# First unit's row scores issued one per stack tile without unread matmuls, and like layers joined in one block with counting semaphores

## What was changed

All semaphores become `Signal`s, which carry a base, so that a stage of the same name in the same block takes the same semaphores and counts on from where it stood. Nearly all lines of the diff are `then_inc(sem, n)` becoming `then_inc(*sem.up(n))`, and `wait_ge(sem, n)` becoming `wait_ge(*sem.at(n))`; they are left out.

In `project_heads` the job 3's projection is issued after the second stack tile; one row-score group follows each stack tile from the seventh on; the 20 `spin` matmuls go; VectorE's order moves; the v evacuations move between stack tiles. `self_attention` waits on `project_heads`' semaphores in place of the barrier, loses its first 2 `spin` matmuls, and joins after one group of unit 1. Layer 0's projection and self-attention share a block (its next stage begins a new one), and in layer 2 all four layers and the stages ahead of them are one block.

```diff
 class Signal:
+    def at(self, n):
+        return self.sem, self.base + n
+    def up(self, n):
+        self.count += n
+        return self.sem, n
+    def again(self):
+        return Signal(self.sem, self.base + self.count)
...
 def project_heads(...)
-    first_key_stack = NC
+    first_group = NC + 2
+    SHARED = {1: (1, 3), 2: (5, 7)}
...
+            for t in range(3):
+                project(t)
             for t, (i, b) in enumerate(jobs):
                 pe.wait_ge(low_ready, t + 1)
...
                     if n >= 2:
                         emptied(pe, n - 2)
-                    if t >= 2:
-                        spin(core, 1, stack_bank(n))
                     nc.tensor.matmul(stack_bank(n), core.pick[:, 2 * i, c, :], core.high[:, i, half], ...)
                     nc.tensor.matmul(stack_bank(n), core.pick[:, 2 * i + 1, c, :], core.low[:, i, half], ...)
-                    if t >= 2 and c % 2 == 1:
-                        for g in ((t - 2) * NC + c - 1, (t - 2) * NC + c):
-                            if g == 0:
-                                emptied(pe, 0)
-                                emptied(pe, first_key_stack)
-                            elif g == 1:
-                                pe.wait_ge(low_ready, 4)
-                            else:
-                                pe.wait_ge(max_ready, g - 1)
-                            if g >= 2:
-                                for k in range(2):
-                                    spin(core, 1, row_banks(g)[:, k, :])
-                            row_scores(core, 0, g, row_banks(g)).then_inc(rows_ready, 1)
+                    if n == 1:
+                        project(3)
+                    g = n - first_group
+                    if 0 <= g < GROUPS:
+                        if g == 0:
+                            heads.unit_in(pe, 0)
+                        elif g == 1:
+                            pe.wait_ge(low_ready, 4)
+                        else:
+                            pe.wait_ge(max_ready, g - 1)
+                        row_scores(core, 0, g, row_banks(g)).then_inc(rows_ready, 1)
...
-            for t in range(3):
-                if turned:
+            for t in range(len(jobs)):
+                if turned and t + 1 < len(jobs):
                     rotate(t + 1)
+                if t == len(jobs) - 1:
+                    dve.wait_ge(rows_ready, 1)
+                    row_maxima(core, 0, 0, row_banks(0)).then_inc(max_ready, 1)
                 low(t)
-            for n in range(2 * NC):
-                if by_vector(n):
-                    evacuate(dve, n)
-            low(3)
-            for n in range(2 * NC, len(jobs) * NC):
-                g = n - 2 * NC
-                if by_vector(n):
-                    evacuate(dve, n)
+                for n in SHARED.get(t, ()):
+                    if by_vector(n):
+                        evacuate(dve, n)
+            for g in range(1, GROUPS):
                 dve.wait_ge(rows_ready, g + 1)
                 row_maxima(core, 0, g, row_banks(g)).then_inc(max_ready, 1)
...
 def self_attention(...)
-            return ps[:, 2 * (n % 2):2 * (n % 2) + 2, :]
+            return ps[:, 2 * ((n + 1) % 2):2 * ((n + 1) % 2) + 2, :]
...
-            spin(core, 2, ring_bank(0))
             maxima(1, 0)
-            maxima(1, 1)
+            heads.first_maxima_in(pe)
+            heads.values_in(pe)
             join_maxima(0)
+            maxima(1, 1)
             spin(core, 4, ring_bank(1))
...
 build
-            project_layer(first, load_a)
-        for layer in range(L2_LAYERS):
+            heads = project_layer(first, load_a)
             w = l2a
-            self_attention(core, extra=loader(l2b, ins["l2b"][layer]), fold=...)
-            last = layer == L2_LAYERS - 1
-            with core.joined():
+            for layer in range(L2_LAYERS):
+                attended = self_attention(core, heads, load_b, ...)
...
-                attention_output(core, w["wo_t"], z, w["bo"], w["bv"], after=second)
+                attention_output(core, w["wo_t"], z, w["bo"], w["bv"], before=attended, after=second)
```

More of the change, by code:

```diff
@@ L35, with __init__ @@
 LOOKBACK = 128
+class Signal:
+    def __init__(self, sem, base=0):
+        self.sem, self.base, self.count, self.closed = sem, base, 0, False
+    def at(self, n):
+        assert not self.closed
+        return self.sem, self.base + n
+    def up(self, n):
+        assert not self.closed
+        self.count += n
+        return self.sem, n
+    def again(self):
+        self.closed = True
+        return Signal(self.sem, self.base + self.count)
 class Core:
@@ L42, in __init__ @@
         self.nc, self.ctx, self.ins, self.out = nc, ctx, ins, out
-        self.sets = [[ctx.enter_context(nc.semaphore(f"stage_{i}_signal_{j}")) for j in range(SIGNALS)]
-                     for i in range(2)]
+        self.sets = [[ctx.enter_context(nc.semaphore(f"stage_{i}_signal_{j}")) for j in range(n)]
+                     for i, n in enumerate(SIGNALS)]
         self.n_blocks = 0
@@ L56, in stage, with signals @@
     @contextmanager
-    def stage(self, n_signals=24):
+    def stage(self, name, n_signals):
         if self.shared is None:
             with self.new_block() as (block, signals):
-                yield block, signals
-        else:
[L64 to L72, removed]
+                self.named = {}
+                yield block, [Signal(sem) for sem in signals]
+        else:
+            yield self.shared, self.signals(name, n_signals)
+    def signals(self, name, n):
+        if name in self.named:
+            self.named[name] = [signal.again() for signal in self.named[name]]
+        else:
+            self.named[name] = [Signal(sem) for sem in self.free[:n]]
+            self.free = self.free[n:]
+        assert len(self.named[name]) == n
+        return self.named[name]
     @contextmanager
     def joined(self):
-        with self.new_block() as self.shared:
+        with self.new_block() as (self.shared, self.free):
+            self.named = {}
             yield
@@ L99, in link @@
         count[0] += 1
-        instruction.then_inc(done, 1)
-        engine.wait_ge(done, count[0])
+        instruction.then_inc(*done.up(1))
+        engine.wait_ge(*done.at(count[0]))
     return link
@@ L261, in scale_by_scalar @@
                 nc.scalar.activation(self.target[:, n, :], self.src[:, n, :], ACT.Identity, scale=core.rstd[:, n:n + 1],
-                                     **kw).then_inc(self.scaled_by_scalar, 1)
+                                     **kw).then_inc(*self.scaled_by_scalar.up(1))
     def scaled(self, engine, n):
         if n in self.scalars:
-            engine.wait_ge(self.scaled_by_scalar, sum(m <= n for m in self.scalars))
+            engine.wait_ge(*self.scaled_by_scalar.at(sum(m <= n for m in self.scalars)))
         else:
-            engine.wait_ge(self.scaled_by_vector, sum(m not in self.scalars for m in range(n + 1)))
+            engine.wait_ge(*self.scaled_by_vector.at(sum(m not in self.scalars for m in range(n + 1))))
     def turn(self, pe, k):
@@ L281, in take @@
             self.load.here(act)
-        act.wait_ge(self.turned, NTB * (k + 1))
+        act.wait_ge(*self.turned.at(NTB * (k + 1)))
         if self.scale is not None:
@@ L287, in take @@
         core.nc.scalar.activation(core.x_t[:, k * S:(k + 1) * S], core.ps[:, self.banks[k], :], ACT.Identity,
-                                  **kw).then_inc(self.turned_out, 1)
+                                  **kw).then_inc(*self.turned_out.up(1))
     def ready(self, engine, k):
-        engine.wait_ge(self.turned_out, k + 1)
+        engine.wait_ge(*self.turned_out.at(k + 1))
 def norm_twice(core, first, second):
-    with core.stage(0) as (block, _):
+    with core.stage("norm_twice", 0) as (block, _):
         @block.vector
@@ L537, in project @@
         nc.tensor.matmul(ps[:, 1, 0:B * CK], self.wk, self.ctx_t, start=True, stop=True)
-        nc.tensor.matmul(ps[:, 1, B * CK:2 * B * CK], self.wv, self.ctx_t, start=True, stop=True).then_inc(self.kv_ready, 1)
+        nc.tensor.matmul(ps[:, 1, B * CK:2 * B * CK], self.wv, self.ctx_t, start=True, stop=True).then_inc(*self.kv_ready.up(1))
     def spread_heads(self, dve):
         core = self.core
-        dve.wait_ge(self.kv_ready, 1)
+        dve.wait_ge(*self.kv_ready.at(1))
         for first, dst, mask, bias in ((0, core.k_spread, core.consts["head_rows_scaled"], self.bk),
@@ L566, in fold_values @@
                                              self.wo, start=True, stop=True)
-        last.then_inc(self.product, 1)
+        last.then_inc(*self.product.up(1))
     def evacuate_keys(self, dve):
         core = self.core
-        dve.wait_ge(self.product, 1)
-        core.nc.vector.tensor_copy(core.a[:, :, :], core.ps[:, 2:4, :]).then_inc(self.evacuated, 1)
+        dve.wait_ge(*self.product.at(1))
+        core.nc.vector.tensor_copy(core.a[:, :, :], core.ps[:, 2:4, :]).then_inc(*self.evacuated.up(1))
```

(87 more changed lines are left out.)

861 lines of the change are left out of this document (444 added, 417 removed).

## The program it belongs to

```python
for l in range(N_LAYERS):                       # 4
    h = rmsnorm(x, n1[l])
    qkv = h @ Wqkv[l].T + bqkv[l]
    q, k, v = jnp.split(qkv, 3, axis=-1)
    q = apply_rope(split_heads(q, H), cos, sin)  # 16 heads of 8
    k = apply_rope(split_heads(k, H), cos, sin)
    o = merge_heads(sdpa(q, k, split_heads(v, H), causal_bias)) @ Wo[l].T + bo[l]
    x = x + o
    x = x + cross_attention(rmsnorm(x, n2[l]), memory)
    h3 = rmsnorm(x, n3[l])
    x = x + silu(h3 @ Wg[l].T) * (h3 @ Wu[l].T) @ Wd[l].T
```

## Baseline

| | us |
|---|---|
| three runs | 1503.32, 1503.79, 1507.02 (median 1503.79) |
| profiled execution, its time | 1503.34 |
| its span | 1501.4 |
| PE (TensorE matmul) busy | 1346.4 (90%) |
| DVE (VectorE) busy | 906.2 (60%) |
| ACT (ScalarE) busy | 718.1 (48%) |
| matmuls of `spin` (line 338), 195 of them, two records each | 116.9 |
| mean granted TensorE clock | 0.973 of full speed |

### Its profile

The page is one execution under the profiler, slowest core; times in us unless marked ns, Lnnn a source line. Parts: engine busy times, 40 slices in busy tenths (PEclk is TensorE's granted clock), DMA queues, the critical chain, the costliest instruction groups (busy, mean ns, idle before and its releaser), DMA issues. The chain is left out here.

```text
span 1501.4 us, 27658 instructions
## 1 busy us (share of the span) xinstructions
PE 1346.4 (90%) x11015; PEld 815.9 (54%) x11015; DVE 906.2 (60%) x2240; ACT 718.1 (48%) x1572; POOL 156.4 (10%) x216
## 2 busy tenths in 40 slices
PE   5799898889999888998999799988598999997998
PEld 4444464556545454455544554545245677774776
DVE  4568465754568555866577655854643677775333
ACT  2458322222258554865468446844242566663111
POOL 1212100100003120222013201211000000000000
PEclk9999999999999999999999999999898999998999
DMA  3100000200000000000000000001101100000000
GB/s 114 76 10 3 0 1 1 85 20 1 1 22 3 1 20 11 14 2 8 13 24 2 1 20 22 3 1 45 46 12 41 75 2 1 1 2 1 1 0 15
DMA packets 5455, 27.02 MB, mean 18 GB/s; under 512 B 656, under 2 KB 3024, under 8 KB 4560
## 3 DMA queue, kind: packets, MB, share of 16 engines
q1 hardware_dynamic: 5328, 25.26, 4.6%
HBM read 24.73 MB, written 0.52 MB: 17 GB/s over the span
## 5 line engine op out<-in xcount | busy, mean ns | idle before, releaser
L855 DVE TENSOR_REDUCE minus_max<-ps 128x2 f16<-128x1024 f32 (+2 forms) x320 | 252.3, 826 | 90.2 <-PE ps L845 89.6
L1219 ACT ACTIVATE scratch<-ps 128x512 f32<-128x512 f32 (+1 forms) x480 | 231.5, 537 | 59.0 <-PE ps L1119 52.6
L1381 PEld LDWEIGHTS ps<-weights,hidden 128*128 128x128 f32 x1216 | 144.8, 193 | 28.9 <-issue 24.0
L1193 POOL TENSOR_SCALAR_AFFINE_SELECT scratch<-scratch 128x512 f32<-128x512 f32 x160 | 99.6, 634 | 581.5 <-ACT scratch L1219 581.5
L1381 PE MATMUL ps<-weights,hidden 128*128 128x128 f32 x1216 | 145.3, 276 | 3.9 <-DVE hidden L1448 3.9
L1119 PE MATMUL ps<-stacks 32*128 32x512 f16 (+3 forms) x640 | 141.7, 301 | 0.2
L338 PE MATMUL ps<-pick 128*128 128x512 f16 x390 | 116.9, 394 | 21.4 <-PEq L87 10.0
L1133 PE MATMUL ps<-scratch,stacks 128*32 128x256 f32 (+2 forms) x1600 | 123.7, 390 | 0.0
L1448 DVE TENSOR_TENSOR hidden<-hidden,ps 128x512 f32<-128x512 f32 x88 | 60.3, 687 | 98.0 <-ACT hidden L1421 97.6
L1421 ACT ACTIVATE hidden<-ps 128x512 f32<-128x512 f32 x88 | 52.5, 596 | 135.3 <-PE ps L1360 135.3
L1119 PEld LDWEIGHTS ps<-stacks 32*128 32x128 f16 x640 | 44.9, 92 | 100.1 <-ACT scratch L1219 48.3
(11 more groups left out here) (297 smaller groups left out, 2303.3 us busy)
## 6 DMA issues: line engine op xcount, KB each, us to landing
weights<-in_l3f SPq DMA_DIRECT2D x1, 4184.0 KB, 12.3
weights<-in_l1f SPq DMA_DIRECT2D x1, 3076.0 KB, 10.2
weights<-in_l2b SPq DMA_DIRECT2D x4, 768.5 KB, 4.3
weights<-in_l2a SPq DMA_DIRECT2D x4, 707.5 KB, 4.1
weights<-in_l0f SPq DMA_DIRECT2D x1, 2756.0 KB, 9.3
weights<-in_l3x SPq DMA_DIRECT2D x1, 2126.0 KB, 8.9
weights<-in_l0x SPq DMA_DIRECT2D x1, 2114.0 KB, 10.7
weights<-in_l2f SPq DMA_DIRECT2D x1, 1616.5 KB, 6.6
```

The costliest lines, as they stand in the source:

```text
L855: return core.nc.vector.tensor_reduce(core.minus_max[:, u % 2, i, first:first + HROWS + 1:HROWS], banks[:, :, 0:(i + 1) * P], AX.X, ALU.ma ...
L1193: nc.gpsimd.affine_select(diagonal, diagonal, pattern=[[0, HPC], [1, P]], compare_op=ALU.is_ge, fill=0.0, base=0, channel_multiplier=-1).t ...
L1219: nc.scalar.activation(core.head_probs[:, (u % 2) * HPC + k % HPC, at:at + w], ring_bank(place_of_tile(n))[:, 0:w], ACT.Exp, scale=float(H ...
L1381: last = nc.tensor.matmul(ps[:, 4 + h % 2, i * P:(i + 1) * P], core.hidden[:, h % 2, c, i * P:(i + 1) * P], down[:, e * n_chunks + c, :], ...
```

## Expected

With the spins gone, VectorE was expected to bound the stretch from projections to first scores. 1503.8 - 20 (stretch, five times) - 4 (barriers) = 1480, taken as 1482 us for a later first unit; range 1473 to 1493.

## Measured

Faster: a run takes 1.5% less time than it did.

| | before | after |
|---|---|---|
| median, us | 1503.55 (4 runs) | 1481.23 (4 runs, 1480.44 to 1483.04) |
| ratio, 95% interval | | 0.985 (0.9831 to 0.9869) |
| span of the profiled execution | 1501.4 | 1480.0 |
| `spin` matmuls | 390 | 280 |
| mean granted TensorE clock | 0.973 | 0.968 |

The times of before include one run made beside the changed kernel. The table ahead of the prediction gives 195 matmuls of `spin` with two records each; that reading was wrong. There are 390, and 22 of them, 20 in the projections and 2 in self-attention, went five times: 110, which leaves the 280 of after. The prediction does not rest on that number.

A forecast was written before the change was run, and what follows sets the result against it.

The forecast's parts named there:

- Who waits for whom: Projections to first scores: VectorE idles 1.15 to 1.61 us before each maxima pair behind spins; without them it bounds the stretch.
- The v matmuls come later: In the head projections: group 1 waits for the low part ahead of the v matmuls, ending them some 1.6 us later.
- The joining and the first scores: Start of self-attention: joining at about 754.8 instead of 759.26; 4.0 of these 4.5 us counted, five times, 20 us.
- The barrier behind self-attention: Before the attention's output in layer 2: the barrier goes, about 1.0 us each of four times, 4 us.
- The barrier ahead of self-attention: Between the last maximum and the joining: its removal lies within the 4.5 us, with no size of its own.
- The clock: Projections or first unit: without spins TensorE falls to 1.2 GHz, some 6 us lost in each of five, about 1512; slower 0.04.
- a flat 2 us: First unit of self-attention: it may start with its own maxima further behind, so 1482 is taken instead of 1480.

## Looking back

### Why the prediction was right in its time, and which terms missed

The forecast was 1482 us, for a measured 1481.23 us (1503.55 before). The main cause of the gain is that 20 unread matmuls left TensorE's queue in each of five head projections. With them alone taken out of the kernel before, it went from 1505.13 (its median beside that run) to 1487.72 us; with them put back into the changed kernel it went from 1481.23 back to 1497.66 us. That is 16 to 17 of the 22 us. In one stretch at equal clock it is 3.52 of 4.94 us, taken out in the old order. That the sum met the time so closely was luck: terms of it were off by 2.6 to 4.7 us and cancelled, as told below.

- **Who waits for whom.** The forecast said VectorE idled ahead of each pair of row maxima because TensorE's queue held the unread matmuls, and that without them VectorE would bound the stretch. Shown: 20 matmuls at about 0.215 us are 4.3 us of queue; taking them out shortened the stretch from the projections to the first exp by 3.52 us in the old order (31.23 to 27.71), and putting them back lengthened it by 4.15 us in the new one. The six last maxima, once in three pairs with idle time between, ran in 5.40 us without a gap. So VectorE does bound the stretch now. The Trainium skill, "PSUM — Partial Sum Buffer", section "Engine vs sequencer instructions", states that matmuls start and complete in program order; the traces agree: with only the 20 unread matmuls out, the joining of the maxima came 25.66 us after the first projection instead of 29.19.
- **The v matmuls come later.** Forecast: they end 1.6 us later, because the second row-score group (group 1) waits for the last low part ahead of them. Measured: they begin 0.79 us later (14.73 us after the first projection instead of 13.94) and end 0.90 us later (16.62 instead of 15.72). The v matmuls started at 732.30 after a projection begun at 717.57; the wait for the low part was 0.59 us. The forecast had the low part later than before, pushed back by the first maximum; it began 0.30 us earlier (13.69 us after the first projection instead of 13.99), and with the old order put back it was at 13.99 again. The likely reason, not tested by itself, is that the first stack tiles now come ahead of the fourth projection.
- **The joining and the first scores.** Forecast 4.5 us earlier, counted as 4.0. Measured: the joining came 5.44 us earlier relative to the projections (23.75 us instead of 29.19), and 0.50 us of it was lost again before the first exp (2.54 us instead of 2.04), because a second score group of the next unit now stands between the joining and the first scores, beside the unread matmuls that stood there before too. ScalarE had the joined maxima out at 742.57, but the first scores started at 743.44. Net 4.9 us, five times: 24.7 us where the sum had 20. This term was too small. Of the 1.0 us between 4.5 and 5.44, 0.7 us is that the v matmuls ended earlier than forecast, and 0.6 us was kept for waits between the maxima that did not come; against that the joining began 0.63 us behind the last maximum, not 0.3.
- **The barrier behind self-attention.** Forecast 1.0 us each, 4 us in all, by the 1.02 us of idle time that the trace laid to the barrier ahead of the attention's output. Measured 0.31 us each (first exp to the attention's output, 70.71 to 70.40), 1.2 us in all. This is the step that missed: the idle time's label named the last thing to release TensorE, but TensorE would have waited for VectorE's last product for most of that time anyway. Its product ended only 0.40 us before TensorE went on, and with the barrier gone 0.68 us of idle time stayed.
- **The barrier ahead of self-attention.** It was part of the 4.5 us. With the barriers put back it cost 1.07 us of the stretch in each of the four layers. The two unread matmuls that stood behind it, about 0.43 us of TensorE's queue, had no run of their own.
- **The clock.** The forecast saw it only as the way to a slower kernel (about 1512 us), at 6 us a stretch that no row showed. In the four stretches of layer 2 the granted clock was 1.00 before and after, so the changed kernel did without the unread matmuls there. Safe it was not: in the kernel before with only these taken out, one of the four stretches ran at 0.90 and took 30.01 us where the other three took 27.71. In layer 0's stretch the clock fell from 0.95 to 0.88; it was 0.90 with the unread matmuls put back, and with the barriers put back it was 1.00 and the stretch took 26.67 us instead of 28.60. Elsewhere too the changed kernel spent more time at the 1.2 GHz level: 1.66 us more in layer 0's units (68.19 us at 0.97 instead of 66.53 at 1.00) and 1.58 us between the attention's output and the feed-forward (138.39 us over four layers instead of 136.81). Of the 24.7 + 1.2 = 25.9 us gained, 21.4 came off the span (1501.4 to 1480.0); besides these 3.2 us, 0.4 us were lost before the first projection and 1.0 us from layer 2's last feed-forward on, at a clock of 0.95 in both; what lengthened these two is open. So the sum met the measured time because a gain counted 4.7 us too small stood against a barrier counted 2.8 us too large and 4.6 us of losses that it had only as a flat 2 us.
- **The order of the groups and the joining of blocks** were not separable in the whole time. With the old order put back the kernel took 1479.79 us, with the barriers back 1481.34 us, neither clearly different from the changed kernel's 1481.23, although the stretch was 0.58 us and 1.07 us longer in each. The granted clock covered most or all of it: in the kernel with the barriers the stretch between the attention's output and the feed-forward took 133.45 us over four layers (32.42 us at clock 1.00 in two of them), in the changed kernel 138.39 us (33.84 to 35.33 us at 0.95 to 0.90).

What stays open: why the clock falls more or less, or not at all, between the attention's output and the feed-forward and in layer 0. The same kernel does it differently from run to run (the one with the barriers: 1474.6 us at a mean clock of 0.979, 1483.1 at 0.972). In one execution each, the four stretches between the attention's output and the feed-forward took 136.81 us in the kernel before, 138.39 in the changed one, 136.68 with the old order put back, 133.45 with the barriers put back and 131.36 with the unread matmuls put back. Whether leaner projections or missing barriers make falls likelier is not shown by one execution each. If they do, the unread matmuls at equal clock cost more than the whole times say: the five stretches from the projections to the first exp grew by 20.8 us with them put back, and the kernel by 16.4.

### What to carry to other kernels

Unread matmuls issued to hold the clock are only free where TensorE waits anyway; in a stretch where another engine waits for TensorE's next result, they stand in the queue ahead of it, here at 0.18 to 0.21 us of the stretch for each (3.52 and 4.15 us for 20). Read a barrier's cost from what the engine would have waited for without it, which the trace of before already shows (here the end of VectorE's last product), not from the idle time laid to it. Where two variants differ by less than half a per cent, compare the same stretch at the same granted clock before calling one faster.

### What the runs showed of the hardware

The granted clock of one kernel differs between executions enough to hide real gains: ten executions of the changed kernel with the unread matmuls back had spans of 1494.6 us at a mean clock of 0.973 to 1503.7 us at 0.967, and thirteen of the kernel before had 1500.2 us at 0.974 to 1509.5 at 0.967. A step of 0.001 in the mean clock went with 1.3 to 1.5 us of span (9.3 us over 0.007, and 9.1 over 0.006). With 4.3 us of matmuls taken out of each projection, the four stretches of layer 2 that they left ran at 1.00 in the changed kernel, and three of four did in the kernel before with only these out; the fourth ran at 0.90 and lost 2.30 us.
